# Fifth low part from the end of the last attention pair: VectorE in place of GpSimd

**Profile.** How to read it: one execution, slowest core, us unless ns; L and a number is a source line. 1 busy time by engine, 2 the same in 40 slices (tenths; PEclk the granted TensorE clock), 3 DMA queues, 4 the chain that set the end, 5 groups by cost and what they waited for, 6 DMA issues and landing times.

```text
span 287.3 us, 4352 instructions; the slowest of 8 cores (285.9 to 287.3 us)
## 1 busy us (share of the span) xinstructions
PE 280.0 (97%) x1457; PEld 228.2 (79%) x1457; DVE 164.9 (57%) x363; ACT 187.1 (65%) x373; POOL 203.6 (71%) x214
## 2 busy tenths in 40 slices
PE   7998999999999999999999999999999999999996
PEld 5876777678877888788778877887788788688995
DVE  3788256556664655566546664666456606547663
ACT  0786976576668657875686568656866797743551
POOL 4975896567887739778777877767787979922562
DMA  6800001100000000300000000002300000000000
GB/s 138 288 4 0 1 0 65 74 0 2 0 0 2 0 1 0 139 0 1 1 2 0 0 2 1 0 2 87 132 2 0 0 0 5 1 0 0 2 0 21
DMA packets 2404, 7.01 MB, mean 24 GB/s; under 512 B 397, under 2 KB 974, under 8 KB 2254
## 3 DMA queue, kind: packets, MB, share of 16 engines
q1 hardware_dynamic: 2094, 6.53, 7.1%
q10 hardware_dynamic: 288, 0.20, 0.3%
HBM read 6.60 MB, written 0.13 MB: 23 GB/s over the span
## 4 chain that ended last, share of the span: by engine, by line
PE 90%; DVE 3%; issue 2%; POOL 2%; DMA 1%; ACT 1%; POOLq 0%; DVEq 0%; ACTq 0%
PE score L1021 11%; PE score L1023 10%; PE score L1022 10%; PE o_ps L1021 10%; PE o_ps L1023 9%; PE o_ps L1022 9%; PE misc L1103 7%; PE misc L1085 3%; PE misc L1164 2%; PE misc L1163 2%; PE o_ps L1210 2%; PE o_ps L1045 1%; PE misc L1101 1%; PE misc L1057 1%; PE misc L1102 1%
## 5 line engine op out<-in xcount | busy, mean ns | idle before, releaser
L498 POOL TENSOR_TENSOR p_lo<-p,p_hi 128x512 fp32r<-128x512 f32 (+1 forms) x116 | 150.8, 1303 | 54.1 <-ACT p_hi L570 44.1
L569 ACT ACTIVATE p<-score 128x512 f32<-128x512 f32 (+1 forms) x120 | 72.1, 601 | 68.5 <-PE score L1023 67.9
L794 DVE TENSOR_REDUCE part_max<-misc 128x1 f32<-128x418 f32 (+1 forms) x128 | 76.7, 637 | 32.4 <-PE misc L1103 21.9
L570 ACT ACTIVATE p_hi<-score 128x512 fp32r<-128x512 f32 (+1 forms) x120 | 71.4, 595 | 0.0
L1021 PE MATMUL o_ps<-p_hi,keys_split 128*128 128x512 f32 (+1 forms) x120 | 51.1, 426 | 0.4 <-POOL p_lo L498 0.3
L1021 PE MATMUL score<-g_hi,keys_split 128*128 128x512 f32 (+1 forms) x120 | 47.8, 399 | 0.6 <-DVE g_hi L805 0.5
L1023 PE MATMUL o_ps<-p_lo,keys_split 128*128 128x512 f32 (+1 forms) x120 | 47.4, 395 | 0.0
L1023 PE MATMUL score<-g_lo,keys_split 128*128 128x512 f32 (+1 forms) x120 | 47.3, 394 | 0.0
L1022 PE MATMUL o_ps<-p_hi,keys_split 128*128 128x512 f32 (+1 forms) x120 | 47.3, 394 | 0.0
L1022 PE MATMUL score<-g_hi,keys_split 128*128 128x512 f32 (+1 forms) x120 | 47.2, 393 | 0.0
L1103 PE MATMUL misc<-keys_split,g_hi 128*128 128x418 f32 (+1 forms) x96 | 32.4, 402 | 0.1
(11 more groups left out here) (229 smaller groups left out, 426.9 us busy)
## 6 DMA issues: line engine op xcount, KB each, us to landing
early<-in_units SPq DMA_DIRECT2D x2, 960.0 KB, 5.3
early<-in_units SPq DMA_DIRECT2D x1, 1536.0 KB, 7.4
early<-in_ctx SPq DMA_DIRECT2D x2, 384.0 KB, 5.9
early<-in_wv SPq DMA_DIRECT2D x2, 256.0 KB, 7.0
early<-in_wo_t SPq DMA_DIRECT2D x2, 256.0 KB, 8.6
early<-in_wk_t SPq DMA_DIRECT2D x1, 448.0 KB, 9.0
early<-in_wq_t SPq DMA_DIRECT2D x1, 448.0 KB, 9.3
head<-in_head ACTq DMA_DIRECT2D x1, 130.5 KB, 3.6
```

The costliest lines, as they stand in the source:

```text
L498: nc.gpsimd.tensor_tensor(p_lo[0:k, n % RP, :], p32[0:k, n % R32, :], p_hi[0:k, n % RP, :].bitcast(F32), ALU.subtract).then_inc(lows_done, 1)
L569: nc.scalar.activation(p32[0:k, n % R32, :], score[0:k, n % SBANKS, :], ACT.Exp)
L570: nc.scalar.activation(p_hi[0:k, n % RP, :], score[0:k, n % SBANKS, :], ACT.Exp).then_inc(exps_done, 1)
L794: nc.vector.tensor_reduce(part_max[:, part, c:c + 1], misc[:, i, 0:width], AX.X, ALU.max).then_inc(emptied[i], 1)
```

**Old kernel.**

| | before |
|---|---|
| median of 3 runs | 289.13 us (289.13 to 289.4) |
| the profiled execution's own time | 289.05 us |
| its span, slowest core | 287.3 us (all cores 285.9 to 287.3) |
| TensorE busy | 280.0 us (97%) |
| GpSimd busy | 203.6 us (71%) |
| ScalarE busy | 187.1 us (65%) |
| VectorE busy | 164.9 us (57%) |
| chain that ended last | TensorE 90%, VectorE 3%, GpSimd 2% |
| granted TensorE clock | 1.0 on all cores |

**Reference program.**

```python
x = x + xcond(ctx, layernorm(x), cond)     # 8 x 256 x 128
x = x + ffn(layernorm(x))

# xcond, for each head
kv_in = concatenate((layer_norm(ctx), lat), axis=-2)     # 1601 + 256 rows
logits = einsum('bhqd,bhkd->bhqk', q * attn_scale, k * attn_scale)
w = softmax(logits, axis=-1)
out = einsum('bhqk,bhkd->bhqd', w, v)
return einsum('ble,de->bld', out, Wo)

# ffn: 2 of 16 experts for each token, and a shared one
```

**Modification.** The 116th tile of 120 (n = 115, step 10 of the last pair) joins the tiles whose low part VectorE makes. GpSimd leaves it out; VectorE makes it after its work of that step, behind the spreader patterns of step 8; ScalarE and TensorE wait for it on the other semaphore. The number of parts and their values stay the same.

```diff
-LATE_LOWS = (NT - 13, NT - 9, NT - 3, NT - 1)
+LATE_LOWS = (NT - 13, NT - 9, NT - 5, NT - 3, NT - 1)
```

**Predicted.** TensorE was taken as the bound, losing 0.9 us to GpSimd's queue; with perhaps 0.2 us given back, 289.13 less 0.7 to 0.8 made 288.4 us, range 288.0 to 289.2.

**Effect.** The kernel needs nearly the same time, 0.27% less.

| | before | after |
|---|---|---|
| median | 289.2 us | 288.51 us |
| ratio, 95% interval | | 0.9973 (0.9963 to 0.9982) |
| the profiled execution's own time | 289.05 us | 288.4 us |
| its span, slowest core | 287.3 us | 286.6 us |
| all cores | 285.9 to 287.3 us | 285.4 to 286.6 us |

The kernel became faster by 0.27%, between 0.18 and 0.37%; of 289.2 us that is 0.8 us (the medians lie 0.7 us apart). One of the eight executions after, 315.58 us with a lower granted clock on one die, is left out of the ratio. Each core starts its work at its own time (VectorE's second spreader cast, the row `g_lo<-pattern`, starts between 243.7 and 245.1 us on the cores of before), so spans of single cores can't carry a difference of this size. The stretch from that cast to the first matmul of the last projections can.

The account below looks back on a forecast made before the run.

Parts of the forecast that it names:

- two idle times: TensorE, end of last pair: 0.51 us and 0.19 us lost, plus 0.11 us at each restart; together 0.9 us.
- GpSimd's queue is full behind a weight split: End of last pair: GpSimd finishes a weight split at 247.77, then makes three low parts in a row, 4.23 us.
- The downstream parts: Behind the fifth part: ScalarE's exponentials start 0.3 us sooner; behind the last product one chain passes the gain through.
- The time of the moved part: Fifth part on VectorE: 0.7 us alone, 1.07 us beside GpSimd, ready by 248.0, wanted by TensorE at 248.56.
- three meetings of the two engines: VectorE and GpSimd stretch each other at three meetings in 4 us, giving back perhaps 0.2 us of the gain.
- the last part: End of last pair: the last two low parts should be ready 0.05 to 0.15 us before they are wanted.
- The other side: Moved part meets weight split, parts come late: 0.9 us stays lost, 0.3 us added, 289.4 us; chance of slower 0.08.

**Why the prediction was right, and where its sizes were off.**

**The bound and the cause.** The prediction said that TensorE runs back to back there except for two idle times of 0.9 us together, both because GpSimd's queue is full behind a weight split. That is the main cause of the measured 0.8 us (ratio 0.9973, 0.9963 to 0.9982; 289.2 to 288.51 us), and the runs show it. On every core the stretch from VectorE's last spreader cast to the last projections fell from 8.57 to 7.73 us. With the part left on GpSimd and only the weight split made later, it fell to 7.72 us too (288.39 us). With the fourth part from the end moved in place of the fifth, GpSimd had as little work as in the change, and the stretch grew to 8.76 us (289.41 us).

**The downstream parts.** It said that ScalarE's exponentials would start 0.3 us sooner and that the rest would pass through as one chain. They started at 248.77 in place of 249.10, and from the last projections to the end both kernels take 33.6 to 33.7 us.

**The time of the moved part.** It was said to be ready by 248.0 us, at 1.07 us beside GpSimd. This step missed: it took 1.50 us and ended at 248.32. The 1.07 us of the trace before was taken for a slowdown; it is a wait for GpSimd's running instruction, and how long it lasts depends on when VectorE comes. Here it came 0.96 us ahead of that instruction's end. It still ended 0.25 us ahead of its matmul at 248.57, and its weight load started 0.19 us ahead of it, so nothing was lost by it.

**What is given back.** The prediction took off about 0.2 us for three meetings of the two engines. This term was mis-sized, and it named the wrong cause: 0.92 us of lost time was counted and 0.84 us was gained, so 0.08 us is missing. It isn't the meetings either: with the weight split moved out of the way as well, VectorE's parts took 0.7 us and the stretch was the same 7.72 us. Nearly all that is missing lies at the last part, made by VectorE before and after. The prediction had it ready 0.05 to 0.15 us before it is wanted and counted nothing for that. It was ready 0.10 us before, and that is not early enough: its end at 251.98 lets its weight load start at 252.04, 0.04 us ahead of its matmul, and the step behind it is 0.30 in place of 0.23 us. That part hangs on the last scores through two exponentials, 1.1 us, and a subtraction, 0.69 us, and hides completely only while TensorE is late for some other reason. That this chain is the remaining bound is read from the trace; no run shortened it.

**The time.** 288.4 us was predicted and 288.51 us measured. The forecast of 0.7 to 0.8 us less agrees with the ratio, but in part by luck: the 0.2 us taken off for meetings, which cost nothing, stood in for 0.08 us lost elsewhere.

**The other side.** Its route to a slower kernel, meeting the weight split so that parts come late, was real as a mechanism: with the fourth part from the end moved in place of the fifth, VectorE's subtraction delayed GpSimd's fifth part from 1.29 to 1.72 us, and 0.19 us were lost.

**What to carry to other kernels.**

An engine busy 71% of the time can still be the one that holds up TensorE: look at its queue just ahead of the wait, and take out what isn't due there, be it the late item or the one in front of it. Before an item is given to another engine, read what stands ahead of it in that engine's program: with the eleventh part from the end moved, which stood behind outputs that wait for TensorE, a 0.7 us subtraction cost 2.9 us (292.12 us beside 289.24). Measure such small gains on a stretch between two events of the same core, which here repeated to 0.02 us while spans of cores differed by 1.4 us.

**What the runs showed of the hardware.**

- A 128x512 subtraction of two SBUF tensors took VectorE 0.69 us alone and up to 1.53 us beside GpSimd, where in the meetings shown here its end came 0.54 or 0.55 us behind the end of GpSimd's instruction. The row's duration includes the wait, so its excess isn't work: with GpSimd's weight split out of the way the same two rows took 0.68 and 0.70 us in place of 1.50 and 1.53. The same was seen on GpSimd: 1.74 us in place of 1.29, and the end 1.16 us behind VectorE's. The Trainium skill, "SBUF — State Buffer", section "Who interferes with whom", calls the pair of ports that the two engines share an exclusive lock; these ends agree.
- When both engines had work queued, they took turns: the weight split, VectorE's part, GpSimd's part, VectorE's next. So VectorE's instruction, though ready later, delayed GpSimd's next one by 0.43 to 0.45 us (1.72 and 1.74 us in place of 1.29).
- With the eleventh part from the end given to VectorE, TensorE sat idle for 1.83 us on every core, behind eight short matmuls (128x129). After it the granted clock fell on five cores and stayed at 1.0 on three. On one core it was 0.62 and 0.70 in the next two stretches of 2.5 us, steps between matmuls went from 0.23 to 0.43 us (the 1.2 GHz level), and the stretch took 13.0 us where a core at full clock took 12.2, 0.8 us more. The steps themselves cost 1.5 us; about half came back, as the idle times at the tail were gone on that core. With the stall itself, about 2.1 us, the 0.8 us makes the 2.9 us of that run.
- A low part has to be there ahead of its matmul, as the weight load ran ahead of it. A part that ended 0.25 us ahead, with the load 0.19 us ahead, cost nothing; one that ended 0.10 us ahead, with the load 0.04 us ahead, stretched the next step from 0.23 to 0.30 us.
